# Another order of VectorE's tokens in the expert stage

## The diff under test

In the middle of VectorE's turn M0 moves up ahead of Z1 and S1, Y2 ahead of S1, and S2 from behind Z2 to behind Y3. The tokens are the same ones, and no other engine's list changes.

```diff
     PE_ORDER = "E0 Z3' P0 M1 Z0 P1 E2 Z1 P2 M0 Z2 P3"
     ACT_ORDER = "P0 A2 Z0 P1 A3 Z1 P2 A0 Z2 P3 A1 Z3"
-    DVE_ORDER = "M1 Y0 E0 Z0 S0 Y1 N0 Z1 S1 M0 Y2 Z2 S2 N1 Y3 Z3 S3"
+    DVE_ORDER = "M1 Y0 E0 Z0 S0 Y1 N0 M0 Z1 Y2 S1 Z2 N1 Y3 S2 Z3 S3"
     POOL_ORDER = "P0 P1 N0 P2 N1 P3"
```

## What the kernel has to compute

```python
scores = h.mean(axis=1) @ router_w + router_b
top1 = jnp.argmax(scores, axis=-1)                       # one of 4 experts for each graph
out = adj @ (h @ expert_w[top1])                         # computed as (adj @ h) @ expert_w
s  = segment_sum(out.sum(axis=1), top1)                  # sums and sums of squares by expert,
ss = segment_sum((out * out).sum(axis=1), top1)          # over all graphs
y = relu((out - mean[top1]) * inv[top1] * gamma[top1] + beta[top1])
x = x + y
```

## Where the time went without the edit

| | |
|---|---|
| median of 3 runs | 1494.19 us (1493.53 to 1496.65) |
| profiled execution, own time | 1495.77 us |
| its span in the trace | 1493.6 us |
| mean granted TensorE clock | 0.981 of full speed |
| busy over the span: PE, DVE, ACT, POOL | 95%, 76%, 68%, 29% |
| one group in the expert stage, M0 to M0 | some 17.2 us |
| S (addition of a square, DVE) alone / beside GpSimd's addition | 0.68 / 1.05 us |
| candidate (part of M, DVE) in M0 / in M1 | 0.21 / 0.87 us |

### One profiled run, no edit

The page is one execution under the profiler, slowest core; times in us unless marked ns, Lnnn a source line. Parts: engine busy times, 40 slices in busy tenths (PEclk is TensorE's granted clock), DMA queues, the critical chain, the costliest instruction groups (busy, mean ns, idle before and its releaser), DMA issues. The chain is left out here.

```text
span 1493.6 us, 38696 instructions
## 1 busy us (share of the span) xinstructions
PE 1414.9 (95%) x11154; PEld 1253.3 (84%) x11155; DVE 1129.8 (76%) x2689; ACT 1017.0 (68%) x3145; POOL 439.5 (29%) x528
## 2 busy tenths in 40 slices
PE   7899999999999999999999999999869999999886
PEld 6888899989999999999999999999757777777765
DVE  4777778878787887878888787887767767776676
ACT  4666677777777777777777777777755555555586
POOL 0222222323322233233233322323223443444100
PEclk9899999999999999999999999999979999999999
DMA  5955665566666555666655566665524322222897
GB/s 179 264 135 133 145 149 137 130 141 155 162 156 155 139 130 136 155 158 160 156 144 130 134 156 156 161 158 132 142 73 137 136 96 81 77 71 66 306 381 300
DMA packets 141802, 228.28 MB, mean 153 GB/s; under 512 B 18356, under 2 KB 34740, under 8 KB 141748
## 3 DMA queue, kind: packets, MB, share of 16 engines
q1 hardware_dynamic: 133300, 210.86, 54.6%
q10 hardware_dynamic: 8448, 16.78, 2.9%
HBM read 88.10 MB, written 38.80 MB: 85 GB/s over the span
## 5 line engine op out<-in xcount | busy, mean ns | idle before, releaser
L269 POOL TENSOR_TENSOR prob<-prob,norm 128x512 f32<-128x512 f32 x256 | 266.3, 1040 | 745.7 <-DVE norm L373 745.7
L302 ACT ACTIVATE prob<-logits,neg_max 128x128 f32<-128x128 f32 x1024 | 398.2, 393 | 86.0 <-DVE neg_max L362 86.0
L43 PE MATMUL bank<-hT_hi,w_hi 128*128 128x256 f32 x1024 | 303.9, 297 | 8.0 <-ACT v L326 5.4
L43 PE MATMUL bank<-hT_hi,w_lo 128*128 128x256 f32 x1024 | 293.4, 286 | 0.0
L43 PE MATMUL bank<-hT_lo,w_hi 128*128 128x256 f32 x1024 | 293.1, 286 | 0.0
L357 DVE SCALAR_TENSOR_TENSOR logits<-scores_ps,adj 128x512 f32<-128x512 f32 x256 | 176.7, 690 | 110.0 <-PE scores_ps L421 107.0
L309 ACT ACTIVATE probT<-probT_ps 128x512 f32<-128x512 f32 x256 | 152.7, 596 | 103.5 <-PE probT_ps L428 99.1
L43 PEld LDWEIGHTS bank<-hT_hi,w_hi 128*128 128x128 f32 x1024 | 199.6, 195 | 16.0 <-issue 7.7
L43 PEld LDWEIGHTS bank<-hT_lo,w_hi 128*128 128x128 f32 x1024 | 199.7, 195 | 0.0
L43 PEld LDWEIGHTS bank<-hT_hi,w_lo 128*128 128x128 f32 x1024 | 199.4, 195 | 0.0
L302 ACT ACTIVATION_READ_ACCUMULATOR prob<-logits,neg_max 128x1 f32 x1024 | 194.3, 190 | 0.0
(11 more groups left out here) (133 smaller groups left out, 2788.3 us busy)
## 6 DMA issues: line engine op xcount, KB each, us to landing
stack<-qk SPq DMA_DIRECT2D x768, 128.0 KB, 2.5
x_in<-in_x SPq DMA_DIRECT2D x32, 512.0 KB, 4.4
x_res<-in_x SPq DMA_DIRECT2D x64, 256.0 KB, 3.0
x_dram<-x_res SPq DMA_DIRECT2D x64, 256.0 KB, 2.5
x_in<-x_dram SPq DMA_DIRECT2D x32, 512.0 KB, 3.7
y<-outs ACTq DMA_DIRECT2D x16, 1024.0 KB, 10.5
w_hi<-x_dram SPq DMA_DIRECT2D x7, 1024.0 KB, 12.3
out_dram<-outs SPq DMA_DIRECT2D x20, 256.0 KB, 2.0
```

The lines of the kernel that those rows point to most:

```text
L43: last = nc.tensor.matmul(out, a, b, start=(n == 0), stop=(n == len(terms) - 1))
L269: nc.gpsimd.tensor_tensor(prob[:, slot], prob[:, slot], norm[:, slot].unsqueeze(2).to_broadcast([N, R, N]), ALU.mult).then_inc(normed, 1)
L302: last = nc.scalar.activation(prob[:, slot, r], logits[:, slot, r], ACT.Exp, bias=neg_max[:, slot, r:r + 1], accum_out=row_sum[:, slot, r: ...
```

## Expected

The prediction saw the expert stage bound by a loop of three engines, TensorE waiting once per group. 14 groups x 0.7 = 9.8 us, so 1494.2 - 9.8 = 1484.4 us, range 1478 to 1490.5.

## Timing with the edit

The edit saved 0.63% of the run time.

| | before | after |
|---|---|---|
| median | 1495.42 us (4 runs) | 1483.26 us (4 runs) |
| range | 1493.53 to 1496.79 | 1481.72 to 1484.12 |
| profiled execution, its span | 1493.6 us | 1482.0 us |
| mean granted TensorE clock | 0.981 | 0.980 |

The ratio of after to before on record is 0.9937, with a 95% interval of 0.9913 to 0.9960: the kernel is faster. The medians lie 12.2 us apart; the ratio on record is not their quotient (0.9919), and on 1495.4 us its interval stands for 6 to 13 us.

A forecast was written before the change was run, and what follows sets the result against it.

The forecast's parts named there:

- The mechanism named: Expert stage: TensorE's 1.31 us wait per group is for routing M0; moved 1.20 us earlier, TensorE then waits for M1.
- 0.7 us per group: Expert stage: estimated gain of the 1.31 us TensorE wait, in some 14 of 16 groups, 9.8 us in all.
- the second gap wholly filled: VectorE's idle 0.66 us while ScalarE copies z: the second such gap should fill wholly with a moved addition.
- the first hardly: VectorE's first idle gap hardly fills, because ScalarE is still making h of the next group.
- The way to slower that was named: Moved operations land in GpSimd's additions: 0.65 us lost per group, 9 us in all, 1503 us; slower by over 0.2%: 0.06.

## Afterwards

### Why the prediction was right, and which term was off

**The main cause.** Before the change VectorE's own turn of 17.17 us, one pass through its list (mean of ten turns; the listed waits in it are for its register loads and for ScalarE's copies, none for TensorE), set the length of a group of four graphs in the expert stage; the change shortens the turn to 16.05 us. TensorE's own work, some 15.7 us a turn by its shortest half turn of 7.83 us, stays below both. Of the 1.12 us, 0.54 come from S2 (the addition of graph 2's square), now in VectorE's second idle gap; 0.40 from the stretch with M0 (the routing of graphs 0 and 1) and S1, of them 0.29 the first gap, 0.67 to 0.38 us, and the rest mostly a shorter handover behind M0, which now goes straight into a split; and 0.20 from S0 (the addition of graph 0's square), which meets less of a GpSimd addition (1.21 to 1.01 us). The early routing is the condition: before the change TensorE's scores for M1 (the routing of graphs 2 and 3) came only 0.04 to 0.14 us before VectorE read them in nine of eleven groups, so that a filled second gap alone would soon have waited for TensorE. With the additions moved and M0 left behind them and behind the copy of graph 2's means, VectorE did wait for TensorE, and the kernel took 1505.3 us instead of 1490.7. The earlier routing also helps by itself: with it alone moved the turn took 16.58 us and the kernel 1485.4 us instead of 1490.7, mostly because S0 then met hardly any of GpSimd's addition (0.70 us).

**The mechanism named was right.** The prediction read TensorE's 1.31 us wait as one for the routing, not for the split that the row names, and said that TensorE would then hang on M1 at the end of VectorE's turn, so that only filled gaps pay. In both kernels the product starts 2.0 us after `top`, the last result of M0. With M0 alone moved ahead TensorE still waited in most groups, 0.2 to 0.8 us, now for the experts of M1 (the product behind them started 1.9 us after the `top` of M1), and the turn shortened only by what VectorE itself saved.

**The term that was too small: 0.7 us per group.** From the routing product of the second turn to that of the last full one, 14 groups, TensorE's timeline before shows

```profile
1124.52 0.34 PE L926 MATMUL router_ps<-rw,mean_h 128*2 128x4 f32 x8
...
1362.77 0.34 PE L926 MATMUL router_ps<-rw,mean_h 128*2 128x4 f32 x8
```

and after

```profile
1123.60 0.34 PE L926 MATMUL router_ps<-rw,mean_h 128*2 128x4 f32 x8
...
1346.72 0.34 PE L926 MATMUL router_ps<-rw,mean_h 128*2 128x4 f32 x8
```

that is 238.25 against 223.12 us: 15.1 us less, 1.08 per group. The estimate of 0.7 was the second gap wholly filled (0.66 us) and the first hardly. The second gave 0.54 us, less than said, and the first 0.29. Two terms were not in the estimate: the handover behind M0, some 0.11 us, and S0. Its collision with GpSimd's addition stood in the rows (1.05 against 0.68 us), but only as a price to be paid, not as one that could shrink, as it did by 0.20 us. That this is paid for in time was shown with GpSimd's addition of graph 1 cut to 8 of its 512 columns and the old order kept: the kernel took 7.7 us less.

**What hid the error: 4.4 us lost behind the loop.** In the one profile of each kernel, the gain of 15.1 us reached the end as 11.6 us between the two spans. A small head start goes the other way: at 1123.60 the kernel was already 0.9 us ahead, before the new order had run a group. Then the last full turn lost 0.95 us: S3 came 0.13 us after the start of a GpSimd addition and took 1.70 us, M1 was late, and TensorE waited 0.84 us. VectorE's timeline after:

```profile
1346.99 1.70 DVE L828 TENSOR_TENSOR sums<-sums,square 128x512 f32 x1
1348.61 0.14 DVE L846 TENSOR_TENSOR score<-router_ps,rb 2x4 f32<-2x4 f32 x1
```

Another 3.0 us went in the transposes ahead of the normalisation, where the granted clock differs. The windows (length, busy time and instructions of PE, PEld, DVE, ACT, POOL, granted clock, DMA share, GB/s), before:

```profile
1390.20:1395.00 4.80, 4.76 (x43) 4.78 (x44) 4.06 (x9) 0.00 (x0) 0.00 (x0) 1.00 1.01 380
```

and after:

```profile
1375.10:1382.00 6.90, 6.86 (x35) 6.88 (x36) 4.76 (x9) 0.00 (x0) 0.00 (x0) 0.54 1.02 378
```

That is nearly all at 1.2 GHz where the kernel before had 2.4 GHz, and from the first product there to the first transpose of the normalisation 12.95 us instead of 9.94. TensorE had stood still for 2.72 us ahead of it in both, waiting for GpSimd's last addition, so the change's part in it isn't shown; see the last section. The normalisation itself was another 0.5 us longer. Together: 15.1 + 0.9 - 0.95 - 3.0 - 0.5 = 11.6 us.

**The way to slower that was named** (M0 and the moved additions landing in GpSimd's additions) did not occur in the loop: S1, S2 and M0's candidate (a step of the routing) kept their 0.67, 0.70 and 0.21 us. Such collisions are real, though: with the additions moved and M0 late, colliding additions took up to 1.8 us. A group took 17.88 us there, of which the collisions' share is not shown.

So the total (1484.4 us forecast, 1483.3 measured) was met closer than its parts: 1.08 us per group instead of 0.7, less 4.4 us behind the loop that nothing in the sum stood for. That closeness is luck. The kernel before had medians of 1490.7, 1494.0 and 1495.4 us in its different sets of runs, a spread of four times the miss of 1.1 us, and the clock behind those 3.0 us differs among the profiles of the six kernels.

### What to carry to other kernels

Ask first which engine waits for no other: its turn is the length of the loop, and a wait on the busiest engine may only follow from it. Then ask by how much the others are early: here TensorE's scores lay ready 0.04 to 0.14 us before they were read, so a second loop was nearly as long. In such a case ask of each move which of the two paths it shortens. Moving the routing alone took 0.59 us off a turn, moving the addition into the second gap as well brought it to 1.07, and filling the gaps with a late routing made the kernel slower. An operation that blocks behind another engine's is a term of the sum in both directions, and its size follows from when the two start, which any move in the order shifts.

### What the runs showed of the hardware

An addition of two SBUF tiles of 128x512 on VectorE (S, a square added to its expert's sum) that starts beside a GpSimd addition of 128x512 stands until that one is done: in the collisions between 1160 and 1335 us it ends some 0.55 us after GpSimd's end, whatever its start, with 0.70 to 1.82 us in all six kernels together, against 0.68 alone. The other way round GpSimd stands: where S begins up to 0.1 us before it, S keeps its 0.68 us and GpSimd's addition takes up to 1.85 us instead of 1.30 (the kernel with the additions moved and M0 late). The split z_lo, which reads one of its operands from PSUM, kept 0.67 to 0.69 us beside such additions. The Trainium skill, "SBUF — State Buffer", section "Who interferes with whom", states that a VectorE instruction with two SBUF inputs contends with a GpSimd instruction that reads SBUF, and that the order of issue decides which one blocks; these traces agree on the large additions, both ways round. They don't on a small one: after the change the candidate, an operation of the routing with two SBUF inputs of 2x4, took 0.21 us at 1244.46, inside what the profile shows as a GpSimd power of 128x2 from 1244.33 to 1245.04, and so in all eleven groups from 1160 to 1335 us. Whether the power holds up VectorE for a part of its time only, or its span in the profile is longer than its work, isn't shown.

The transposes behind TensorE's idle 2.72 us ran at differing clocks: their median was 273 ns before the change, and 421 ns after it and with M0 alone moved, while the other three kernels had both durations. In the two windows shown above, 273 ns stand with a granted clock of 1.00 (the 2.4 GHz level) and 421 ns with 0.54 (nearly all 1.2 GHz). The wait was 2.72 us in all six. The Trainium skill, "TensorE: Matmul & The Clock Gate", section "What's actually happening", calls the number of slow matmuls at the start of a kernel variable from run to run of the same kernel. Here it is a wait in the midst of one, and the number varies too, but six profiles, one of each kernel, can't part chance from order.

Loading experts' numbers into registers is dear: VectorE stands 2.3 to 3.1 us for four of them, and TensorE's product that needs two starts 1.8 to 2.1 us after `top` where nothing else holds it.
